# Output bias, gamma product and residual of the multi-head layer in two halves of two row tiles

## The diff under test

Three pieces of work on the 128x1024 tile are each cut in two of 128x512, and each half has its own signal: the bias addition starts when two of the four output rows are there, the product with gamma when two normalised rows are there, and the residual addition when the product of its half is there. The statistics of the two norms that read these results (four instructions each, one for each row tile) now wait for the first half ahead of their first row and for the second half ahead of their third. The list of each engine keeps its order, with the two halves one behind the other. TensorE signals the output rows twice, and its own wait on the bias addition is for both halves.

```diff
@@ -249,11 +249,11 @@
         inv_ready = Signal("inv_ready", 2)
         agg2_ready = Signal("agg2_ready", 2)
         oT_ready = Signal("oT_ready", 2)
-        wop_ready = Signal("wop_ready")
-        o_ready = Signal("o_ready")
+        wop_ready = Signal("wop_ready", 2)
+        o_ready = Signal("o_ready", 2)
         xb_ready = Signal("xb_ready")
-        og_ready = Signal("og_ready")
-        x2_ready = Signal("x2_ready")
+        og_ready = Signal("og_ready", 2)
+        x2_ready = Signal("x2_ready", 2)
 
         x_dram = x.rearrange("b (t p) c -> b p t c", p=P)
         out_dram = out.rearrange("b (t p) c -> b p t c", p=P)
@@ -408,17 +408,18 @@
                     xc[s][:, :, :], xc[s][:, :, :],
                     b_rows[:, 2, :].unsqueeze(1).broadcast_to([P, NT, C]), ALU.add).then_inc(xb_ready.sem, 1)
 
-            def residual2(w):
-                if w is None:
-                    return
-                s = w.s
-                xb_ready.wait(pool, w)
-                og_ready.wait(pool, w)
-                nc.gpsimd.tensor_tensor(xc[s][:, :, :], xc[s][:, :, :], hn[s][:, :, :],
+            def residual2(w, half):
+                if w is None:
+                    return
+                s, ts = w.s, slice(2 * half, 2 * half + 2)
+                if half == 0:
+                    xb_ready.wait(pool, w)
+                og_ready.wait(pool, w, half + 1)
+                nc.gpsimd.tensor_tensor(xc[s][:, ts, :], xc[s][:, ts, :], hn[s][:, ts, :],
                                         ALU.add).then_inc(x2_ready.sem, 1)
 
             def slot(a, b, c, d):
-                gat_values(b, 1); deviation(a, 0); deviation(c, "in"); residual2(c); gat_residual(b, 1, 0)
+                gat_values(b, 1); deviation(a, 0); deviation(c, "in"); residual2(c, 0); residual2(c, 1); gat_residual(b, 1, 0)
                 deviation(c, 3); gat_residual(b, 1, 1); deviation(b, 2); plus_beta(b); residual0(a, 0)
                 residual0(a, 1); gat_values(c, 3); deviation(a, 1); gat_residual(c, 3, 0)
                 gat_residual(c, 3, 1)
@@ -633,11 +634,12 @@
                 src = {0: x_in, "in": hn}.get(norm, xc)[s]
                 if norm == 0:
                     dve.wait_ge(x_loaded[s], w.turn(16, 16))
-                elif norm == "in":
-                    o_ready.wait(dve, w)
-                else:
-                    {1: x1_ready, 2: xg_ready[1], 3: x2_ready}[norm].wait(dve, w, 1 if norm == 3 else 2)
                 for t in range(NT):
+                    if norm in ("in", 3):
+                        if t % 2 == 0:
+                            {"in": o_ready, 3: x2_ready}[norm].wait(dve, w, t // 2 + 1)
+                    elif norm != 0 and t == 0:
+                        {1: x1_ready, 2: xg_ready[1]}[norm].wait(dve, w, 2)
                     last = nc.vector.bn_stats(stats[s][:, t, :], src[:, t, :])
                 last.then_inc(stats_ok[norm].sem, 1)
 
@@ -822,30 +824,32 @@
                 nc.vector.tensor_tensor(qT[w.s][:, p, :], ps[:, BANK[f"G2.{p}"], :], kT[w.s][:, p, :],
                                         ALU.mult).then_inc(oT_ready.sem, 1)
 
-            def o_out(w):
-                if w is None:
-                    return
-                wop_ready.wait(dve, w)
-                nc.vector.tensor_tensor(hn[w.s][:, :, :], rows_in(BANK["WO"]),
-                                        b_rows[:, 0, :].unsqueeze(1).broadcast_to([P, NT, C]),
+            def o_out(w, half):
+                if w is None:
+                    return
+                ts = slice(2 * half, 2 * half + 2)
+                wop_ready.wait(dve, w, half + 1)
+                nc.vector.tensor_tensor(hn[w.s][:, ts, :], rows_in(BANK["WO"])[:, ts, :],
+                                        b_rows[:, 0, :].unsqueeze(1).broadcast_to([P, 2, C]),
                                         ALU.add).then_inc(o_ready.sem, 1)
 
-            def times_gamma(w):
-                if w is None:
-                    return
-                hn_ready["in"].wait(dve, w, NT)
-                nc.vector.tensor_tensor(hn[w.s][:, :, :], hn[w.s][:, :, :],
-                                        b_rows[:, 1, :].unsqueeze(1).broadcast_to([P, NT, C]),
+            def times_gamma(w, half):
+                if w is None:
+                    return
+                ts = slice(2 * half, 2 * half + 2)
+                hn_ready["in"].wait(dve, w, 2 * half + 2)
+                nc.vector.tensor_tensor(hn[w.s][:, ts, :], hn[w.s][:, ts, :],
+                                        b_rows[:, 1, :].unsqueeze(1).broadcast_to([P, 2, C]),
                                         ALU.mult).then_inc(og_ready.sem, 1)
 
             def slot(a, b, c, d):
                 statistics(a, 0); inverse_sums2(c, 1); weights_out2(c, 2, 3); weights_out2(c, 3, 0)
                 weights_out2(c, 3, 2); mean_and_variance(a, 0); gat_weights(b, 1, 0, 0, 1, 2, 3)
                 norm2(c, 0); gat_weights(b, 1, 1, 0); shift_of_norm(a, 0); norm2(c, 1)
-                gat_weights(b, 1, 1, 1, 2, 3); gat_weights(b, 1, 2, 0, 1, 2); o_out(c); statistics(c, "in")
+                gat_weights(b, 1, 1, 1, 2, 3); gat_weights(b, 1, 2, 0, 1, 2); o_out(c, 0); o_out(c, 1); statistics(c, "in")
                 mean_and_variance(c, "in"); gat_weights(b, 1, 2, 3); gat_norm(b, 1, 0)
                 gat_weights(b, 1, 3, 0); shift_of_norm(c, "in"); gat_weights(b, 1, 3, 1, 2, 3)
-                gat_norm(b, 1, 1); times_gamma(c); gat_norm(b, 1, 2); statistics(c, 3); masked_max0(a, 0)
+                gat_norm(b, 1, 1); times_gamma(c, 0); times_gamma(c, 1); gat_norm(b, 1, 2); statistics(c, 3); masked_max0(a, 0)
                 mean_and_variance(c, 3); gat_norm(b, 1, 3); gat_out(b, 1, 0); masked_max0(a, 1)
                 shift_of_norm(c, 3); masked_max0(a, 2); lrelu0(a, 0); masked_max0(a, 3); gat_out(b, 1, 1)
                 softmax_shift0(a); statistics(b, 2); lrelu0(a, 1); mean_and_variance(b, 2); lrelu0(a, 2)
@@ -1147,7 +1151,7 @@
                 if t == 0:
                     oT_ready.wait(pe, w, 2)
                 last = to_row(w, qT, wqkvo[:, 3, :, :], BANK["WO"], t, C, 2)
-                if t == NT - 1:
+                if t % 2:
                     last.then_inc(wop_ready.sem, 1)
 
             def slot(a, b, c, d):
@@ -1158,7 +1162,7 @@
                 pT2_dve[2].wait(pe, c, 2); inverse_spread(c, 1); aggregate2(c, 1); gat_aggregate(b, 1, 0)
                 o_rows(c, 0); transposed(a, 0, 0); o_rows(c, 1); transposed(a, 0, 1); o_rows(c, 2)
                 transposed(a, 0, 2); o_rows(c, 3); transposed(a, 0, 3); gat_aggregate(b, 1, 1)
-                o_ready.wait(pe, c); u_columns(a, 0); v_rows(a, 0, 0); u_columns(a, 1)
+                o_ready.wait(pe, c, 2); u_columns(a, 0); v_rows(a, 0, 0); u_columns(a, 1)
                 gat_aggregate(b, 1, 2); gat_aggregate(b, 1, 3); scores0(a, 0)
                 gnorm[1].wait(pe, b, 3); scores0(a, 1); scores0(a, 2); scores0(a, 3)
                 masked0.wait(pe, a, 3); transposed(c, 3, 0); v_rows(a, 0, 1); transposed(c, 3, 1)
```

## What the kernel has to compute

```python
def _L2_gnn_ref(x, adj, Wq, bq, Wk, bk, Wv, bv, Wo, bo, gamma, beta):
    ...
    scores = jnp.where(mask, -jnp.inf, scores)
    attn = jax.nn.softmax(scores, axis=-1)
    out = jnp.einsum('bhnm,bmhd->bnhd', attn, V).reshape(b, n, OUT_F)
    out = out @ Wo + bo
    mu = jnp.mean(out, axis=-1, keepdims=True)
    var = jnp.mean(jnp.square(out - mu), axis=-1, keepdims=True)
    out = (out - mu) / jnp.sqrt(var + LN_EPS) * gamma + beta
    return out
...
# --- layer 2 (adj_preln) ---
h = jnp.maximum(_layernorm(x, axis=-1), 0.0)
x = x + _L2_gnn_ref(h, adj, ...)
# --- layer 3 (adj_preln) ---
h = jnp.maximum(_layernorm(x, axis=-1), 0.0)
x = x + _L3_gnn_ref(h, adj, L3_gnn_W, L3_gnn_a)
```

## Baseline

| what | before |
|---|---|
| time, median of 3 runs (lowest to highest) | 2955.24 us (2955.03 to 2955.32) |
| the profiled execution: its time, its span | 2957.13 us, 2955.3 us |
| TensorE matmul busy | 2861.2 us, 97% |
| VectorE busy | 2128.1 us, 72% |
| ScalarE busy | 1681.7 us, 57% |
| GpSimd busy | 826.8 us, 28% |
| granted TensorE clock, mean | 0.987 |
| the chain that ended last: TensorE, VectorE, GpSimd | 78%, 12%, 6% |
| in it, line 417 (residual), line 641 (statistics), line 829 (bias) | 3%, 3%, 1% |

### Profiler output for the unedited kernel

How to read it: one execution, slowest core, us unless ns; L and a number is a source line. 1 busy time by engine, 2 the same in 40 slices (tenths; PEclk the granted TensorE clock), 3 DMA queues, 4 the chain that set the end, 5 groups by cost and what they waited for, 6 DMA issues and landing times.

```text
span 2955.3 us, 67578 instructions
## 1 busy us (share of the span) xinstructions
PE 2861.2 (97%) x27382; PEld 2009.4 (68%) x27382; DVE 2128.1 (72%) x5596; ACT 1681.7 (57%) x3554; POOL 826.8 (28%) x917
## 2 busy tenths in 40 slices
PE   6899999999999999999999999999999999999975
PEld 4567767667767667767667767667767667767654
DVE  4576877776877776877776877776877776877664
ACT  2555656655656655656655656655656655656632
POOL 2123232233232233232233232233232223222321
PEclk8999999999999999999999999999999999999997
DMA  3001011101011101011101011101011101011000
GB/s 102 22 23 44 23 44 44 37 30 44 23 44 44 37 30 44 23 44 44 37 30 44 23 44 44 38 29 44 23 45 44 39 28 44 23 37 37 34 19 29
DMA packets 58838, 109.86 MB, mean 37 GB/s; under 512 B 5568, under 2 KB 41408, under 8 KB 58528
## 3 DMA queue, kind: packets, MB, share of 16 engines
q1 hardware_dynamic: 58032, 104.61, 10.6%
q0 software_dynamic: 496, 0.92, 0.3%
HBM read 88.21 MB, written 17.30 MB: 36 GB/s over the span
## 4 chain that ended last, share of the span: by engine, by line
PE 78%; DVE 12%; POOL 6%; issue 2%; ACT 1%; DMA 0%; POOLq 0%; SPq 0%; DVEq 0%; ACTq 0%
PE ps L967 19%; PE ps L1075 11%; PE ps L1101 8%; PE ps L1110 8%; PE ps L973 8%; PE ps L1137 8%; PE ps L1024 8%; PE ps L958 4%; DVE stats L641 3%; POOL rstd L367 3%; POOL xc L417 3%; DVE pB L753 2%; PE ps L1012 2%; DVE nb L658 1%; DVE hn L829 1%
## 5 line engine op out<-in xcount | busy, mean ns | idle before, releaser
L389 POOL TENSOR_TENSOR qx<-qx,xc 128x512 f32<-128x512 f32 x128 | 163.5, 1277 | 873.3 <-ACT qx L529 873.3
L641 DVE BATCH_NORM_STATS2 stats<-xc 128x6 f32<-128x256 f32 x384 | 134.7, 413 | 328.5 <-POOL xc L399 264.1
L448 ACT ACTIVATE hn<-xc,nb,rstd 128x256 f32<-128x256 f32 x384 | 209.1, 592 | 163.8 <-DVE nb L658 160.6
L1075 PEld LDWEIGHTS ps<-vals,pA 128*64 128x64 f32 x8192 | 257.1, 140 | 60.3 <-issue 60.3
L967 PE MATMUL ps<-wgat,hT 128*128 128x264 f32 x1024 | 274.6, 403 | 4.6 <-ACT hT L457 4.6
L1075 PE MATMUL ps<-vals,pA 128*64 128x65 f32 x8192 | 269.6, 225 | 7.7 <-DVE pA L753 7.7
L1075 PE MATMUL ps<-vals,pB 128*64 128x65 f32 x8192 | 265.6, 224 | 6.1 <-DVE pB L753 6.1
L1075 PEld LDWEIGHTS ps<-vals,pB 128*64 128x64 f32 x8192 | 251.3, 139 | 22.6 <-issue 22.6
L457 ACT COPY hT<-ps 128x1024 f32<-128x1024 f32 x128 | 129.7, 1013 | 227.6 <-PE ps L958 223.4
L1101 PE MATMUL ps<-qx,qT 64*128 64x512 f32 x1024 | 249.8, 615 | 1.1 <-DVE hn L767 0.9
L364 POOL TENSOR_SCALAR rstd<-mv 128x4 f32<-128x4 f32 x160 | 74.7, 467 | 608.3 <-DVE mv L650 608.3
(11 more groups left out here) (145 smaller groups left out, 6116.8 us busy)
## 6 DMA issues: line engine op xcount, KB each, us to landing
qT<-r_dram SPq DMA_DIRECT2D x64, 512.0 KB, 4.0
hT<-r_dram SPq DMA_DIRECT2D x64, 512.0 KB, 4.9
x_in<-in_x SPq DMA_DIRECT2D x32, 512.0 KB, 4.0
out_x<-xc SPq DMA_DIRECT2D x32, 512.0 KB, 3.0
pX<-in_adj SPq DMA_DIRECT2D x1, 1024.0 KB, 7.7
r_dram<-growT SPq DMA_DIRECT2D x64, 8.0 KB, 1.3
pX<-in_L_gnn_W SPq DMA_DIRECT2D x2, 256.0 KB, 5.0
pA<-in_L_gnn_a POOLq DMA_DIRECT2D x8, 64.0 KB, 9.2
```

The lines of the kernel that those rows point to most:

```text
L641: last = nc.vector.bn_stats(stats[s][:, t, :], src[:, t, :])
L1075: last = nc.tensor.matmul(ps[lo:hi, BANK[f"G{g}.{h}"], t * DV:(t + 1) * DV], gat_p[s][h % 2][:, j, t * P + lo:t * P + hi], vals[s][:, j, h ...
```

## Expected

The prediction took TensorE, busy 97% of the span, as the bound. It summed 9 us from full slots and 2.6 us from filling slot and drain to 11.6 us, kept 10, and forecast 2945 us, range 2940 to 2954 us.

## Measured

Run time stayed within half a per cent, down by 0.16%.

The changed kernel took 2952.25 us (median of 17 launches), the kernel before 2956.49 us beside it (17 launches): a ratio of 0.9984, 95% interval 0.9977 to 0.9991. So it is faster by 0.16%, or 4.2 us. (One of the 17 launches took 3684.58 us at a mean granted clock of 0.749 and is left out of the ratio; the others lie between 2948.34 and 2953.83 us.) The forecast was 2945 us, with a range of 2940 to 2954 us.

A forecast was written before the change was run, and what follows sets the result against it.

The forecast's parts named there:

- 11.6 us in its sum: Whole kernel: 9 us from closing the gap in full slots plus 2.6 us from filling slot and drain; 10 kept.
- TensorE bounds the kernel: Whole span: TensorE is busy 97% of it, and the rest of a slot is its own work.
- only one wait in each slot is in reach: Layer 3's normalised rows, 150 to 2840 us: 15.5 us in 32 waits, 6.5 us once and about 9 us in 31.
- The links get shorter: Chain before the normalised rows' wait: bias addition ends 0.6 us sooner, statistics gain 0.7 us, together some 1.3 us.
- the gap closes: TensorE's wait at layer 3's transposes in full slots: 1.3 us of shorter links closes it, 9 us less.
- The drain gives 1.3 us: Kernel's end, where the chain runs bare: the shorter links save 1.3 us.
- the 0.6 us forecast: Bias addition: its first half runs while TensorE still makes rows, so it ends some 0.6 us sooner.
- the 0.7 us forecast: Statistics after the residual: two of four run beneath the residual's second half, 0.7 us more.
- The filling slot gives 1.3 us: Slot where the pipeline fills, with the chain taken to run bare: the shorter links save 1.3 us.
- The 6.5 us wait: TensorE's single longest wait for layer 3's normalised rows, placed by the forecast where the pipeline fills.
- The way to the other side: Full slots: halves push GpSimd and VectorE work together, a later release comes 0.3 us later; about 2963 us, slower chance 0.05.

## Looking back

### Why the forecast held in its range and missed in its sum

The main cause of the measured outcome: the time that the halves win ends at an instruction of another chain. Behind the statistics stand the mean and variance (VectorE), a power (GpSimd), a shift (VectorE), the normalised rows (ScalarE) and TensorE's transposes of them, and it is there that TensorE waits. In VectorE's list the mean stands behind a masked maximum of layer 0, and this waits for TensorE's scores (1.21 us in the changed kernel, no wait before). So a full slot, a pass of the pipeline in which every engine has all its work, takes 88.51 us where it took 88.59 us, and 30 of them give 2.4 us. Most of the rest of the measured 4.2 us comes from the end of the program: 2.3 us in the drain, where the last item is alone and no scores are in the way, less 0.9 us in a slot ahead of it. With the mean moved ahead of that masked maximum, after which the power and the shift took less time as well, a slot takes 88.05 us and the changed kernel 2937.33 us instead of 2952.25.

That the time lies in the forecast's range (2940 to 2954 us) is luck: of the 11.6 us in its sum, 9 us were to come from the full slots, and they gave 2.4 us. The gain of 0.16% falls among the outcomes within 0.2% of before, to which the forecast gave a chance of 0.27.

**TensorE bounds the kernel, and only one wait in each slot is in reach.** Right. It was busy 97% of the span before and after, and the gains and losses show in its waits.

**The links get shorter by some 1.3 us in each slot.** Right in kind, and a little low. The statistics ended 2.4 us after the scores' start before and 1.0 us after it now, 1.4 us sooner. The forecast had let the first half of the residual meet the second half of the product and counted little of its earlier start, and it does meet it: the halves take 1.43 us on average, up to 1.60 us, and the shortest took 1.26 us. The Trainium skill says of such meetings in "SBUF — State Buffer", section "Who interferes with whom": a VectorE instruction with two inputs in SBUF contends with a GpSimd instruction that reads SBUF. The traces agree where VectorE's instruction began first: the power takes 1.57 us when it begins 0.07 us behind VectorE's two-input addition, and 1.04 us when that was moved away. A power that had begun first took 1.04 us even beside such an instruction (31 times in each kernel, 0.3 us ahead of it).

**So the gap closes, 0.29 us x 31 = 9 us.** This is the step that failed, and in two ways. First, the gap did not close: it went from 0.28 to 0.21 us. The forecast subtracted 1.3 us of shorter links from a gap of 0.28 us as if nothing stood between them. But the mean waits behind a masked maximum, and this had next to no time left to the scores: it began 2.27 us after their start, and in no full slot of the kernels traced did it begin sooner than 2.17 us after it. The chain from there on (mean, power of 1.57 us, shift of 1.23 us, first rows) kept its length, so just these 0.1 us came through (0.08 us at the transposes). The bias addition in halves alone gave 88.51 us a slot, product and residual in halves alone gave 88.51 us, and all three gave 88.51 us: each is enough to reach the stop, none passes it. The forecast had seen that the shift was stretched and hoped that it might come free; it moved together with its neighbours and stayed at 1.23 us. Making power and shift short, with the mean left behind the masked maximum, closed the gap too (2943.17 us). So the gap stays open only with the two stretched instructions behind the stop. That it needs the stop at the scores as well was not run by itself, as power and shift were short wherever the mean had been moved. By an estimate from the timelines it does in the changed kernel: with the mean moved the shift began 4.61 us after the scores' start instead of 5.27 us, so even at 1.23 us it would end 0.66 us sooner, and 0.37 us are enough. In the kernel before, with the mean alone moved, the shift began only 0.15 us sooner where 0.45 us were needed, so there its shorter length was needed too.

**The value of the gap.** Second, a gap recorded at 0.28 us was worth 0.54 us. Where it closed, a slot fell from 88.59 to 88.05 us, 16.2 us in 30 slots, and the kernel before with only the mean moved was 15.6 us faster. From the scores' start to the transposes took 7.42 us before and 6.97 us with the mean moved, 0.45 us in all, and the transposes and products behind the wait lose another 0.17 us before they run at their pace again; 0.08 us of it comes back later in the slot. The Trainium skill, "Perfetto Trace Analysis", section "Tensor Engine Instruction (MATMUL, LD_WEIGHTS)", says that the ends of TensorE's instructions in a profile are computed and not observed. The trace agrees: without a wait the transposes begin 6.97 us after the scores' start, though the scores are written down as 7.13 us long, so an idle time counted from such an end is 0.16 us too short here. Had the gap closed as forecast, 2945 us would thus have been too slow a forecast (the changed kernel with the mean moved took 2937.33 us); one error partly hid the other.

**The drain gives 1.3 us.** Too low: 2.3 us, for the wait there fell from 15.7 to 13.4 us. The chain that ended last, before and then after, shows the pieces (start us, us, engine, line):

```profile
2901.37 1.24 DVE hn L829
...
2908.50 1.24 DVE hn L837
...
2909.87 2.35 POOL xc L417
2912.25 1.41 DVE stats L641 x4
```

```profile
2899.40 0.69 DVE hn L832
...
2905.87 1.68 DVE hn L841
2907.61 1.27 POOL xc L418
2908.91 0.76 DVE stats L643 x2
```

From the last normalised row to the end of the statistics (the last three lines of each) took 5.16 us and now takes 3.80 us; the bias addition gives 0.55 us, near the 0.6 us forecast, and some 0.3 us lie in shorter handovers and the first statistics. Of the 1.36 us the statistics give 0.65 us, near the 0.7 us forecast. The residual gives 1.08 us, as its first half had already run, and the product takes 0.44 us of that back: its second half began 0.14 us behind that first half of the residual and was stretched to 1.68 us. So starting the first half of the residual early was worth some 0.6 us here, which the forecast had nearly left out.

**The filling slot gives 1.3 us.** Wrong twice. The 6.5 us wait isn't one of the filling pipeline: it lies at 2834 us, in the slot where item `a` has run out. And it grew to 7.4 us. Before, GpSimd and VectorE there (start us, us, engine, line, operation, [idle before, releaser]):

```profile
2832.54 1.04 POOL L367 TENSOR_TENSOR rstd<-rstd,minus_half 128x4 f32<-128x4 f32 x1
2832.57 0.75 DVE L777 SCALAR_TENSOR_TENSOR xc<-qT,minus_one,qx 128x512 f32<-128x512 f32 x1
...
2833.61 0.16 DVE L658 SCALAR_TENSOR_TENSOR nb<-mv,rstd 128x4 f32<-128x4 f32 x1 [0.28 <-POOL rstd L367]
```

After:

```profile
2827.98 0.74 DVE L779 SCALAR_TENSOR_TENSOR xc<-qT,minus_one,qx 128x512 f32<-128x512 f32 x1
2828.05 1.57 POOL L367 TENSOR_TENSOR rstd<-rstd,minus_half 128x4 f32<-128x4 f32 x1
...
2829.65 1.22 DVE L660 SCALAR_TENSOR_TENSOR nb<-mv,rstd 128x4 f32<-128x4 f32 x1 [0.93 <-POOL rstd L367]
```

The power had begun 0.03 us ahead of VectorE's addition of layer 1 (line 777, 779 after) and now began 0.07 us behind it, and the shift, which had begun ahead of GpSimd's next addition, now began 0.05 us behind it (2829.60 us): 1.6 us longer together. The changed kernel was 3.0 us ahead at its last scores (2744.8 against 2747.8 us), and 0.55 us of this was there already at the scores of the fourth item (259.78 against 260.33 us), so that part is not the full slots' doing. It was 2.0 us ahead at the last transposes of attention weights (2889.8 against 2891.8 us), and 4.1 us ahead at the end.

**The way to the other side**, a masked maximum released later in each slot, didn't come: in the full slots no matmul of TensorE has a wait for one. It is near, though: in the changed kernel the third masked maximum, which stands behind the shift, ended 0.08 us ahead of the first normalised rows (1417.68 and 1417.76 us), and TensorE needs both.

### What to carry to other kernels

Before a shorter link is subtracted from a wait, read the list of each engine along the chain for an instruction of another chain that stands between: when the first chain gets ahead, it stops at that instruction's own wait. A move in the list can be worth more (15.6 us here, for one instruction group moved one place) than cutting the work (4.2 us), though much of the 15.6 us came from a shift that was no longer stretched and not from the place itself. A short wait of TensorE that recurs in each pass should be priced by the distance between starts of the same instruction with and without it, not by the idle time that the trace writes beside it. And work of two engines that read the same memory should be checked for what it will run beside after it has moved, and which of the two begins first, for the stretch can appear as well as vanish.

### What the runs showed of the hardware that was not expected

Which of two instructions began first decided which was stretched. A power of 128x4 elements on GpSimd took 1.57 us when it began 0.07 us behind a VectorE addition of 0.74 us, and 1.04 us when it began 0.03 us, 0.30 us or 0.55 us ahead of a VectorE instruction that long. A shift of 128x4 elements on VectorE took 1.23 us when it began 0.05 us behind a GpSimd addition of 1.26 us, and 0.16 us when it began 0.08 us ahead of one. So 0.1 us of timing decides over 0.5 to 1.1 us, and the tiny instruction that comes second waits for most of the large one.

The launches of one kernel fall in groups some 3 to 4 us apart (with the bias addition alone in halves: three at 2951.2 to 2952.0 us, eight at 2954.2 to 2956.1 us). The granted clock at the start differs between profiled executions: from 100 to 120 us the mean was 0.89 in the changed kernel's and 1.00 in that of the kernel with the bias addition alone in halves. The second execution, which took 2951.56 us, was 2.1 us ahead of the changed kernel at the fourth item's scores (257.68 against 259.78 us) and still 2.1 us ahead at 1408.46 against 1410.57 us, with slots of the same length. That these clocks explain the groups of launches is likely but not shown, as only single executions have a trace. It does mean that differences of 1 to 3 us between these kernels are told by the slots' lengths, not by the medians.
